# A graph network on one core: one tile of the sort's one-hots moves from VectorE to ScalarE

## The chip, the cores and the metric

The kernel runs on one core of a Trainium2 chip. The metric is the device time of one execution in microseconds (us); the median of three timed runs before the change is 8155.0 us (8152.99 to 8168.82).

## The reference, cut to what matters

The network has 12,500 nodes and 412,500 edges, and two layers of message passing. Each layer turns the 48 attributes of an edge into a small weight matrix by a two-layer perceptron, multiplies the node features of one end by it, and takes the mean of these messages over the edges of each node at the other end. Batch normalisation follows.

```python
w = relu(edge_attr @ w1 + b1) @ w2 + b2            # per edge
msg_s = einsum('ei,eij->ej', x[dst], wa) * inv     # layer 1, scalars
msg_v = einsum('ei,eij,ec->ejc', x[dst], wb, sh1)  # layer 1, vectors
out = segment_sum(msg, src, N) / counts
```

The segment sum is the hard part: edges arrive sorted by `dst`, and the messages have to be added up by `src`.

## The kernel before, in words

Edges are handled in 403 steps of 1024 (8 tiles of 128). In each layer every step does this:

- SyncE (SP) loads the edge attributes two steps ahead, and three steps ahead a window of 128 node rows and a `slot_row`.
- TensorE makes the hidden layer (`hidden_product`), ScalarE applies the relu into `hidden`; TensorE turns the window's nodes into keys (`pick_slots`, `key_product`), ScalarE copies them (`move_slots`, `move_keys`). `edge_product` j = 0 to 3 multiplies the two, VectorE's `choose` j = 0 to 3 and `join_keys` make messages of that, `message_rest_part` and `message_low_part` split them in three bfloat16 parts.
- The messages are then sorted into mail by receiver. For each of the two halves c of a step (4 tiles, `PAIRS`), `sort_messages(s, c)` multiplies four one-hot tiles of 128 x 640 with the messages. A one-hot tile compares `ramp` (0 to 639 in each row) with the edge's position `pos`; VectorE makes it in `positions(s, c)` by one `is_equal` (line 1704). ScalarE moves the sorted rows into `box` (`fill_box`), GpSimd (POOL) sends them to memory.

Layer 1 makes the one-hots of both halves on VectorE, and SP stores those of c = 1 (`store_hots`); layer 2 makes only c = 0 on VectorE and loads c = 1 (`load_hots`). After the steps of a layer the mail is read back and added up per node (`count_mail` on VectorE, `tally` on TensorE, `spread_last` on ScalarE). There ScalarE already makes one of five one-hots of 500 columns by a Square (line 1238) and a Relu (line 1242).

Each engine has a body for step s, written out by hand, and runs it in order; two steps make one turn of its loop:

- ScalarE: `fill_box(s-2, 1)`, `move_keys(s+1)`, `relu(s+1)`, `move_slots(s+2)`, in layer 2 `move_vectors(s+2)`, `fill_box(s-1, 0)`.
- VectorE: `choose` 0 and 1 of s, the rest part of s-1, `slots(s+2)`, in layer 2 `place(s+2)`, the low part of s-1, `positions(s-1, 0)`, `join_keys`, `choose` 2 and 3, `join_keys`, `factors(s+1)`, in layer 2 `edge_vectors(s+1)` (lines 1568 and 1575), in layer 1 `positions(s-1, 1)` last.
- TensorE: `edge_product` 0 and 1 of s, `sort_messages(s-2, 1)`, `key_product(s+1)`, `edge_product` 2 and 3, `hidden_product(s+1)`, `pick_slots(s+2)`, `sort_messages(s-1, 0)`.
- SP: `load_attributes(s+2)`, `load_window(s+3)`, then in layer 1 `store_hots(s-1)`, which waits for the last one-hot of that step, in layer 2 `load_hots(s)`.

Engines wait for each other by semaphores. `slots` (line 1642) needs the window and the `slot_row` landed; `choose` needs `edge_product`; `edge_product(s, 0)` needs `relu(s)` and `move_keys(s)`, and each `edge_product` needs the `choose` two before it.

Of the kernel before, what the change touches and what calls it, by code (L numbers as in the profile page):

```python
# [39 lines left out]
BF16 = mybir.dt.bfloat16  # L40
# [4 lines left out]
ACT = mybir.ActivationFunctionType  # L45
AX_X = mybir.AxisListType.X

P = 128
# [65 lines left out]
def after(eng, sem, value):  # L114

    if not isinstance(value, int) or value > 0:
        eng.wait_ge(sem, value)
# [595 lines left out]
def edge_layer(nc, a, dram, keep, total, layer):  # L713
# [18 lines left out]
    with ExitStack() as ctx:  # L732
        def sb(name, shape, dt):
            return ctx.enter_context(nc.sbuf_tensor(f"{name}_{layer}", shape, dt))
# [4 lines left out]
        def sem(name):  # L739
            return nc.alloc_semaphore(f"{name}_{layer}")  # L740

        def two(name):
            return [sem(f"{name}_even"), sem(f"{name}_odd")]
# [38 lines left out]
        M0, R0, L0, N0 = SUMMED, SUMMED + F, SUMMED + 2 * F, SUMMED + PARTS  # L782
        dest_idx = sb("dest_idx", [P, 4], U32)
        ramp = sb("ramp", [P, SLOTS * P], F16)
        number = sb("number", [P, 2, PER_CHUNK * SLOTS], F32)
        off_by = sb("off_by", [P, 2, IN_BUCKET], BF16)
        tally_sb = sb("tally_sb", [PARTS, 2, IN_BUCKET], F32)
# [79 lines left out]
        numbers_set = sem("numbers_set")  # L867
        hot_ready = sem("hot_ready")
        hot_moved = two("hot_moved")
        sorted_done = sem("sorted_done")  # L870
        boxed = sem("boxed")
        mailed = [sem(f"mailed{j}") for j in range(4)]
# [75 lines left out]
        with nc.Block() as block:  # L948
            @block.sync
            def _(sp):  # L950
# [31 lines left out]

                def store_hots(s):
                    after(sp, hot_ready, 2 * (s.n + 1))
                    sp.sem_inc(gate, 1)
                    sp.dma_start(dram["hots"][bass.ds(s.n, 1), :, :].rearrange("o p k -> p (o k)"),
                                 hot_rows[:, s.odd, :]).then_inc(hot_moved[s.odd], 16)
# [172 lines left out]
            def _(act):  # L1160
# [16 lines left out]
                def by_mail():  # L1177
                    def relu(s):
                        after(act, hid_done, s.n + 1)
                        after(act, weights_ready, PAIRS * (s.n - 1))  # L1180
                        nc.scalar.activation(hidden[:, s.odd, :], hid_ps[:, :], ACT.Relu,  # L1181
                                             bias=b1[:, :]).then_inc(hidden_ready, 1)
# [19 lines left out]
                    def fill_box(s, c):  # L1202
# [4 lines left out]
                                       sort_ps[:, 0:SLOTS * SORTED].rearrange("p (k r) -> p k r", r=SORTED)[:, :, 0:RC]  # L1207
                                       ).then_inc(boxed, 1)

                    def body(s):  # L1210
                        if s.has_prev and s.prev().has_prev:
                            fill_box(s.prev().prev(), 1)
                        if s.has_next:
                            move_keys(s.next())
                            relu(s.next())
                        if s.later(2):
                            move_slots(s.later(2))
                            if not first:
                                move_vectors(s.later(2))
                        if s.has_prev:  # L1220
                            fill_box(s.prev(), 0)
# [38 lines left out]
                            move_vectors(s)  # L1260
                    move_keys(Step(0, 0))
                    every_step(act, body)
                    for s, c in ((LAST.prev(), 1), (LAST, 0), (LAST, 1)):
                        fill_box(s, c)
                    every_bucket(act, settle)
# [63 lines left out]
            def _(pe):  # L1329
# [23 lines left out]
                def by_mail():  # L1353
# [55 lines left out]
                    def sort_messages(s, c):  # L1409
                        if first:  # L1410
                            after(pe, hot_ready, 2 * s.n + c + 1)
                        elif c == 0:
                            after(pe, hot_ready, s.n + 1)
                        else:
                            after(pe, hot_moved[s.odd], (s.half + 1) * 16)
                        after(pe, message_low, s.n + 1)
                        after(pe, numbers_set, s.n + 1)
                        after(pe, boxed, 2 * s.n + c)
                        pe.sem_inc(gate, 1)
                        for k in range(SLOTS):  # L1420
                            for t in range(PAIRS):
                                mm = nc.tensor.matmul(sort_ps[:, k * SORTED:(k + 1) * SORTED],  # L1422
                                                      one_hot[:, c * (1 + s.odd), t, k * P:(k + 1) * P],
                                                      upper[:, s.odd, c * PAIRS + t, M0:M0 + SORTED],
                                                      start=(t == 0), stop=(t == PAIRS - 1))
                        mm.then_inc(sorted_done, 1)
# [107 lines left out]
            def _(dve):  # L1534
# [51 lines left out]
                def by_mail():  # L1586
# [110 lines left out]
                    def positions(s, c):  # L1697
                        if c == 0:
                            after(dve, sorted_done, 2 * s.n - 1)
                        else:  # L1700
                            after(dve, sorted_done, 2 * (s.n - 1))
                            after(dve, hot_moved[s.odd], s.half * 16)
                        for t in range(PAIRS):
                            ins = nc.vector.tensor_scalar(one_hot[:, c * (1 + s.odd), t, :], ramp[:],  # L1704
                                                          s.cols(pos, c * PAIRS + t, 1), None, ALU.is_equal)
                        ins.then_inc(hot_ready, 1)
# [444 lines left out]
```

## Time and profile before

| | |
|---|---|
| median of the timed runs | 8155.0 us |
| the profiled execution's own time | 8165.01 us |
| its span, first to last instruction | 8163.0 us |
| TensorE matmul busy | 6957.1 us (85%) |
| VectorE (DVE) busy | 7239.0 us (89%) |
| ScalarE (ACT) busy | 3929.2 us (48%) |
| GpSimd (POOL) busy | 1773.2 us (22%) |
| mean granted TensorE clock | 0.982 of full speed |

The steps of layer 1 lie between about 770 and 3200 us, those of layer 2 between about 4390 and 7050 us of the span. Ahead of each, between them and at the end lie the ordering of the edges, the adding up of the mail and the work on nodes. A share of busy time over the whole span mixes these stages, so each is read by itself. In the rows, the name before `<-` is what an instruction writes and the names behind are what it reads; `arena` is one large buffer that holds the one-hots, the keys, the box and the mail. "x4" behind a row of the timeline means four instructions in a row that were merged.

### The profile page before, as it was taken

What the parts mean: (1) busy time and instruction counts of PE and PEld (TensorE: products, weight loads), DVE (VectorE), ACT (ScalarE), POOL (GpSimd) and SP (SyncE); (2) the same over time, 40 slices, a digit from 0 to 9 for tenths busy, and PEclk for the clock granted to TensorE, in tenths of its full rate; (3) what the DMA queues carried; (4) which work ended last, traced back from release to release, by engine and by line L of the source; (5) the groups of instructions that cost most, each with busy time, mean ns of one, the idle gap of its engine ahead of it and who ended that gap; (6) DMA issues with size and microseconds to landing.
All of it is one profiled execution on the core that took longest, in us unless ns stands there. A gap on an engine that the chain in (4) does not pass through costs nothing. (4 is left out here: it accounts for less than half of the span.)

```text
span 8163.0 us, 317467 instructions
## 1 busy us (share of the span) xinstructions
PE 6957.1 (85%) x97278; PEld 4415.8 (54%) x97278; DVE 7239.0 (89%) x22202; ACT 3929.2 (48%) x9204; POOL 1773.2 (22%) x2436
## 2 busy tenths in 40 slices
PE   1783888888888888888885999999999999888887
PEld 1311666666666665333333777777777777533332
DVE  7798999999999998787886999999999999887887
ACT  0000444444444445888881333333333333588887
POOL 0000333333333332000001333333333333200000
PEclk9999999999999999999997999999999999999999
DMA  4003555555555554222223666666666666411111
GB/s 169 2 1 138 181 186 186 186 185 181 186 187 186 186 187 159 78 80 78 78 78 115 196 196 196 196 195 196 196 196 196 196 196 196 128 46 45 46 46 43
DMA packets 633610, 1166.14 MB, mean 143 GB/s; under 512 B 312398, under 2 KB 315821, under 8 KB 632394
## 3 DMA queue, kind: packets, MB, share of 16 engines
q1 hardware_dynamic: 568205, 1020.74, 41.1%
q0 software_dynamic: 64480, 142.48, 4.9%
q14 instruction: 165, 1.35, 0.1%
q10 hardware_dynamic: 720, 0.92, 0.0%
q8 instruction: 40, 0.66, 0.0%
HBM read 729.13 MB, written 434.15 MB: 143 GB/s over the span
## 5 line engine op out<-in xcount | busy, mean ns | idle before, releaser
L1088 POOL DMA_INDIRECT mail<-arena,dest_idx x1612 | 1595.8, 990 | 3367.8 <-ACT arena L1206 3334.8
L1453 PE MATMUL weight_ps<-arena 128*85 128x500 bf16 (+1 forms) x7500 | 1865.4, 381 | 251.2 <-ACT arena L1242 160.0
L1746 DVE TENSOR_SCALAR arena<-ramp,number 128x500 bf16<-128x500 f16 x6000 | 1691.4, 347 | 385.2 <-PE weight_ps L1453 294.2
L1422 PE MATMUL sort_ps<-parts,arena 128*128 128x100 bf16 x32240 | 1727.5, 207 | 340.2 <-DVE arena L1704 298.3
L1422 PEld LDWEIGHTS sort_ps<-parts,arena 128*128 128x128 bf16 x32240 | 1537.1, 96 | 508.0 <-issue 474.1
L1704 DVE TENSOR_SCALAR arena<-ramp,pos 128x640 bf16<-128x640 f16 x4836 | 1585.5, 391 | 0.0
L1672 DVE TENSOR_TENSOR arena<-weight_ps,factor 128x240 f32<-128x240 f32 (+1 forms) x3224 | 1322.7, 441 | 215.1 <-DVE factor L1575 186.0
L1453 PEld LDWEIGHTS weight_ps<-arena 128*85 128x85 bf16 (+1 forms) x7500 | 733.9, 112 | 1361.0 <-issue 919.8
L1405 PE MATMUL weight_ps<-arena,hidden 64*128 64x120 f32 (+1 forms) x12896 | 1334.8, 319 | 95.9 <-DVE arena L1672 60.2
L1181 ACT ACTIVATE hidden<-hid_ps,b_sb 128x512 f32<-128x512 f32 x806 | 553.8, 687 | 1783.4 <-PE hid_ps L1336 1783.4
L1205 ACT COPY dest_idx<-dest 128x1 uint32 (+1 forms) x1612 | 308.7, 192 | 1921.7 <-PE sort_ps L1422 1839.9
L1680 DVE TENSOR_REDUCE parts<-arena 128x80 f32<-128x480 f32 (+1 forms) x1612 | 1180.3, 732 | 27.7
L1405 PEld LDWEIGHTS weight_ps<-arena,hidden 64*128 64x128 f32 x12896 | 975.2, 186 | 263.7 <-issue 145.1
L1238 ACT ACTIVATE off_by<-ramp,number 128x500 bf16<-128x500 f16 x1500 | 1050.3, 700 | 119.1 <-DVE number L1739 81.8
L1242 ACT ACTIVATE arena<-off_by 128x500 bf16<-128x500 bf16 x1500 | 929.7, 620 | 88.3 <-PE weight_ps L1453 22.2
L1336 PE MATMUL hid_ps<-attr,w_sb 64*64 64x512 f32 x3224 | 876.0, 620 | 0.0
L1206 ACT CAST arena<-sort_ps 128x440 bf16<-128x440 f32 (+1 forms) x1612 | 708.1, 439 | 0.0
L1390 PE MATMUL key_ps<-slot_nodes,key_w 128*64 128x24 bf16 x29016 | 601.3, 181 | 6.1 <-DMA key_w<-turned_parts 4.1
L1390 PEld LDWEIGHTS key_ps<-slot_nodes,key_w 128*64 128x64 bf16 x29016 | 525.2, 113 | 72.9 <-issue 7.3
L1940 POOL MEMSET ones_n<- 125x128 f32 x2 | 0.4, 206 | 2161.0 <-POOLq L2093 2161.0
L1197 ACT COPY arena<-key_ps 128x480 f32<-128x480 f32 (+1 forms) x806 | 420.2, 521 | 96.7 <-PE key_ps L1390 19.7
L1363 PEld LDWEIGHTS comb_ps<-at_slot,window 128*96 128x96 bf16 x806 | 96.4, 120 | 668.3 <-issue 668.3
(218 smaller groups left out, 4281.6 us busy)
## 6 DMA issues: line engine op xcount, KB each, us to landing
hots<-arena SPq DMA_DIRECT2D x403, 640.0 KB
arena<-hots SPq DMA_DIRECT2D x403, 640.0 KB
attr<-in_attr SPq DMA_DIRECT2D x1612, 96.0 KB
place_row<-place_rows SPq DMA_DIRECT2D x403, 256.0 KB
arena<-mail SPq DMA_DIRECT2D x150, 550.0 KB, 3.6
arena<-mail SPq DMA_DIRECT2D x150, 312.5 KB, 2.9
mail<-arena,dest_idx POOLq DMA_INDIRECT x1612, 3.9
window<-node SPq DMA_DIRECT2D x403, 33.0 KB
```

The costliest lines, as they stand in the source:

```text
L1088: nc.gpsimd.indirect_dma_start(mail[:, :], bass.IndirectOffsetOnAxis(dest_idx[:, 2 * s.odd + c:2 * s.odd + c + 1], 0), box[:, 2 * s.odd + ...
L1238: nc.scalar.activation(off_by[:, m % 2, :], ramp[:, 0:IN_BUCKET], ACT.Square, bias=number[:, k % 2, at:at + 1], scale=-1.0).then_inc(sprea ...
L1242: nc.scalar.activation(spread_hot[:, m % 2, BATCH - 1, :], off_by[:, m % 2, :], ACT.Relu, bias=1.0, scale=-1.0).then_inc(spread_by_act, 1)
L1336: mm = nc.tensor.matmul(hid_ps[lo:lo + HID, :], w1[lo:lo + HID, :], attr[lo:lo + HID, s.odd, :], start=True, stop=True)
L1390: mm = nc.tensor.matmul(key_ps[HID * h:HID * h + HID, o * PAIRS * NEAR:(o + 1) * PAIRS * NEAR], key_w2[:, o, :], slot_nodes[:, s.odd, h * ...
L1405: mm = nc.tensor.matmul(edge_ps[:, j % 2, h, :], hidden[rows_of, s.odd, j * P:(j + 1) * P], node_key[rows_of, s.odd, j, :], start=True, st ...
L1422: mm = nc.tensor.matmul(sort_ps[:, k * SORTED:(k + 1) * SORTED], one_hot[:, c * (1 + s.odd), t, k * P:(k + 1) * P], upper[:, s.odd, c * PA ...
L1453: mm = nc.tensor.matmul(tally_ps[0:PARTS, odd, 0:IN_BUCKET], mail_in[:, k % 3, i * BATCH + j, 0:PARTS], spread_hot[:, m % 2, j, :], start= ...
L1672: nc.vector.tensor_tensor(keyed[:, j // 2, :, j % 2, :, :], edge_ps[:, j % 2, :, :].rearrange("p h (o c) -> p h o c", c=CW), by_tile.unsqu ...
L1680: nc.vector.reduce_sum(parts[:, s.odd, :, 0:OUT].rearrange("p (h g j) o -> p h g j o", h=2, g=2)[:, :, g, :, :], keyed[:, g, :, :, :, :], ...
L1704: ins = nc.vector.tensor_scalar(one_hot[:, c * (1 + s.odd), t, :], ramp[:], s.cols(pos, c * PAIRS + t, 1), None, ALU.is_equal)
L1746: ins = nc.vector.tensor_scalar(spread_hot[:, m % 2, j, :], ramp[:, 0:IN_BUCKET], number[:, k % 2, i * BATCH + j:i * BATCH + j + 1], None, ...
```

## The change

In every step ScalarE makes the last of the four one-hot tiles of one half: c = 1 in layer 1, c = 0 in layer 2. It squares `pos - ramp` into a new buffer `step_off`, and takes `relu(1 - square)`, which is 1 where they are equal and 0 elsewhere. VectorE makes the other three. `last_hot(s-1)` stands in ScalarE's body of s between `move_keys(s+1)` and `relu(s+1)`. A new semaphore `hot_by_act` is waited for by `sort_messages` of that half and by `store_hots`.

```diff
+        step_off = sb("step_off", [P, SLOTS * P], BF16)
...
+        step_square = sem("step_square")
+        hot_by_act = sem("hot_by_act")
...
                 def store_hots(s):
                     after(sp, hot_ready, 2 * (s.n + 1))
                     sp.sem_inc(gate, 1)
+                    after(sp, hot_by_act, s.n + 1)
+                    sp.sem_inc(gate, 1)
...
+                    def last_hot(s):
+                        c = 1 if first else 0
+                        after(act, hot_by_act, s.n)
+                        nc.scalar.activation(step_off[:], ramp[:], ACT.Square,
+                                             bias=s.cols(pos, c * PAIRS + PAIRS - 1, 1), scale=-1.0
+                                             ).then_inc(step_square, 1)
+                        after(act, step_square, s.n + 1)
+                        if first:
+                            after(act, sorted_done, 2 * (s.n - 1))
+                            after(act, hot_moved[s.odd], s.half * 16)
+                        else:
+                            after(act, sorted_done, 2 * s.n - 1)
+                        nc.scalar.activation(one_hot[:, c * (1 + s.odd), PAIRS - 1, :], step_off[:], ACT.Relu,
+                                             bias=1.0, scale=-1.0).then_inc(hot_by_act, 1)
+
                     def body(s):
...
                             move_keys(s.next())
+                        if s.has_prev:
+                            last_hot(s.prev())
+                        if s.has_next:
                             relu(s.next())
...
                     every_step(act, body)
+                    last_hot(LAST)
...
                             after(pe, hot_moved[s.odd], (s.half + 1) * 16)
+                        if c == (1 if first else 0):
+                            after(pe, hot_by_act, s.n + 1)
...
-                        for t in range(PAIRS):
+                        for t in range(PAIRS - 1 if c == (1 if first else 0) else PAIRS):
```

## Rows read from the trace of the kernel before

**Rows 1.** Busy time by stretch: PE, PEld, DVE, ACT, POOL, then clock, DMA share, GB/s.

```profile
1200.00:1600.00 400.00, 348.54 (x6765) 261.05 (x6765) 395.15 (x1274) 171.26 (x469) 144.15 (x201) 1.00 0.55 186
5600.00:6000.00 400.00, 383.24 (x7124) 286.26 (x7122) 367.20 (x1036) 147.18 (x486) 135.04 (x183) 1.00 0.67 196
```

**Rows 2.** Groups by line in layer 1, 1200 to 3000 us: busy us, mean ns | idle before.

```profile
L1704 DVE TENSOR_SCALAR arena<-ramp,pos 128x640 bf16<-128x640 f16 x2397 | 761.2, 382 | 0.0
L1422 PE MATMUL sort_ps<-parts,arena 128*128 128x100 bf16 x11981 | 638.2, 207 | 219.2 <-DVE arena L1704 218.5 <-ACT arena L1206 0.8
...
L1672 DVE TENSOR_TENSOR arena<-weight_ps,factor 128x240 f32<-128x240 f32 x1198 | 455.2, 401 | 4.8 <-PE weight_ps L1405 4.7
...
L1206 ACT CAST arena<-sort_ps 128x440 bf16<-128x440 f32 x600 | 310.9, 518 | 0.0
```

**Rows 3.** VectorE's waits in the same stretch: us in total, times, longest.

```profile
DVE at_slot L1642 <- DMA slot_row<-slot_rows: 14.5, 40, 0.9
```

**Rows 4.** Timeline of one step in layer 1: start us, us, engine, line.

```profile
2004.56 0.36 SPq L986 DMA_DIRECT2D hots<-arena  x1
...
2006.70 0.56 ACT L1197 COPY arena<-key_ps 128x480 f32<-128x480 f32 x1
...
2008.17 0.35 SPq L974 DMA_DIRECT2D slot_row<-slot_rows  x1
2008.21 1.07 PE L1422 MATMUL sort_ps<-parts,arena 128*128 128x100 bf16 x20
2008.27 0.69 ACT L1181 ACTIVATE hidden<-hid_ps,b_sb 128x512 f32<-128x512 f32 x1 [1.01 <-PE hid_ps L1336]
...
2009.02 1.27 DVE L1704 TENSOR_SCALAR arena<-ramp,pos 128x640 bf16<-128x640 f16 x4
...
2009.31 0.71 PE L1405 MATMUL weight_ps<-arena,hidden 64*128 64x120 f32 x8
...
2010.20 0.40 DVE L1672 TENSOR_TENSOR arena<-weight_ps,factor 128x240 f32<-128x240 f32 x1
```

**Rows 5.** Timeline: the load of slot_row, and its use, in two steps of layer 1.

```profile
2011.30 0.23 DVE L1642 TENSOR_SCALAR at_slot<-slot_row,by_part 128x48 bf16<-128x48 bf16 x1
...
1575.52 0.35 SPq L974 DMA_DIRECT2D slot_row<-slot_rows  x1
...
1578.97 0.24 DVE L1642 TENSOR_SCALAR at_slot<-slot_row,by_part 128x48 bf16<-128x48 bf16 x1 [0.35 <-DMA slot_row<-slot_rows]
```

**Rows 6.** ScalarE's timeline where the mail of layer 1 is added up.

```profile
3503.35 0.70 ACT L1238 ACTIVATE off_by<-ramp,number 128x500 bf16<-128x500 f16 x1
3504.08 0.62 ACT L1242 ACTIVATE arena<-off_by 128x500 bf16<-128x500 bf16 x1
3504.61 0.70 ACT L1238 ACTIVATE off_by<-ramp,number 128x500 bf16<-128x500 f16 x1
```

**Rows 7.** Groups by line in layer 2, 4800 to 6600 us.

```profile
L1405 PE MATMUL weight_ps<-arena,hidden 64*128 64x160 f32 x4375 | 514.3, 341 | 49.9 <-DVE arena L1672 41.8
...
L1672 DVE TENSOR_TENSOR arena<-weight_ps,factor 128x320 f32<-128x320 f32 x1094 | 481.9, 481 | 129.0 <-DVE factor L1575 129.0
...
L1206 ACT CAST arena<-sort_ps 128x250 bf16<-128x250 f32 x547 | 197.1, 360 | 0.0
```

**Rows 8.** Timeline of layer 2, two steps.

```profile
5502.31 0.89 DVE L1672 TENSOR_TENSOR arena<-weight_ps,factor 128x320 f32<-128x320 f32 x2 [0.63 <-DVE factor L1575]
...
5502.95 0.94 PE L1405 MATMUL weight_ps<-arena,hidden 64*128 64x160 f32 x8 [0.30 <-DVE arena L1672]
...
5508.74 0.89 DVE L1672 TENSOR_TENSOR arena<-weight_ps,factor 128x320 f32<-128x320 f32 x2 [0.31 <-DVE factor L1575]
...
5509.44 0.48 ACT L1197 COPY arena<-key_ps 128x384 f32<-128x384 f32 x1
...
5511.37 0.69 ACT L1181 ACTIVATE hidden<-hid_ps,b_sb 128x512 f32<-128x512 f32 x1 [1.45 <-PE hid_ps L1336]
...
5512.00 1.06 PE L1422 MATMUL sort_ps<-parts,arena 128*128 128x100 bf16 x20
```

## The prediction

> **What bounds the kernel now.** I read the busy times by stretch first, because the change touches only the steps of the two layers. In layer 1 VectorE works 395.15 of 400 us and TensorE 348.54; in layer 2 TensorE works 383.24 and VectorE 367.20; ScalarE works 171 and 147 [rows 1]. So layer 1 is VectorE's, layer 2 is near to the limit of two engines, and ScalarE has room in both.
>
> The groups by line give the length of a step. Layer 1 has 1198 `choose` in 1800 us, four per step, so 299.5 steps of 6.01 us [rows 2]. TensorE's idle time ahead of the sort is 219.2 us, 0.73 us per step, and nearly all of it ends with VectorE's one-hots: the very tiles that the change cuts. Layer 2 has 1094 / 4 = 273.5 steps of 6.58 us. There TensorE waited for `choose` 41.8 us, 0.15 per step, and VectorE stood idle 129.0 us, 0.47 per step, behind its own `factor` [rows 7]. The timeline shows this as 0.63 and 0.31 us in alternate steps [rows 8]: no other engine ends that idle time, it is VectorE's sequencer getting through three waits, and in one step of two its loop's branch. For VectorE it is as good as work.
>
> VectorE's waits hold one thing more. In layer 1 it waited 40 times in 300 steps, 14.5 us in all, for the landing of `slot_row` [rows 3]. That small transfer is late because SP issues it in order, behind the store of the one-hots and the attributes: the store is issued at 2004.56, right after the last one-hot, and `slot_row` only at 2008.17, 3.61 us later [rows 4]. VectorE uses it at 2011.30, 3.13 us after issue, without a wait. In another step it was issued at 1575.52 and used at 1578.97, 3.45 after issue, with 0.35 of idle ahead [rows 5]: without the wait VectorE had been there at 3.10. So landings already reach past VectorE's arrival in one step of seven, and this chain starts at VectorE's last one-hot and ends in VectorE.
>
> **What the change removes.** One of VectorE's tiles per step and layer, 806 in all. A tile's own row says 382 ns [rows 2], but tiles overlap: four take 1.27 us [rows 4], so one more costs (1.27 - 0.38) / 3 = 0.297 us. I take 0.297 per step as the most that VectorE itself can give back; 0.382 would be the busy time of a tile alone. All 806 are worth 239 us if nothing else comes to bind.
>
> **What it adds.** On ScalarE a Square and a Relu of 640 columns. With 500 columns they take 0.70 and 0.62 us, the Relu starts 0.73 behind the Square, and the next one 0.53 behind the Relu, 0.09 before it ends [rows 6]. No row has 640 columns. Unchanged they would be 1.32, in proportion to the columns 1.69. Two casts of the same line, 518 ns for 440 columns and 360 ns for 250 [rows 2, 7], give 0.83 ns per column, so 0.12 more each: 0.82 + 0.03 + 0.74, less the overlap of 0.09, is 1.50 us until the next operation can start. The gap between the two could be longer than 0.03, since in layer 1 the Relu has three waits; the dearest such gap in the rows is 0.31 [rows 8].
>
> In layer 1 the pair comes behind `move_keys`, which ends at 2007.26, and can start at 2007.17. `relu(s+1)` starts at 2008.27 now, because `hidden_product` is ready only then (1.01 us idle), and would start at 2008.67: 0.40 late, ending at 2009.36 instead of 2008.96. The next `edge_product` starts at 2009.31, held until 2009.28 by the sort [rows 4]. So 0.32 of the 0.40 is covered by the sort and TensorE is 0.1 late. Half of its 0.71 later, at about 2009.8, the first `choose` could run; it stands at 2010.20 and would stand at 2009.90 after the cut. It fits by 0.1. With the gap of 0.31 it misses by 0.2 in such a step. `move_slots` and `fill_box` slide into the 0.4 of idle ahead of the box and are no later than now.
>
> In layer 2 the pair runs from 5509.83 to 5511.42. `relu(s+1)` starts at 5511.37 now, after 1.45 us of idle, and is at most 0.1 late; the sort that now waits for `hot_by_act` starts at 5512.00, 0.58 behind [rows 8]. Even at 1.69 and a gap of 0.31 it is ready by 5511.9. I take nothing for either. Behind that wait on TensorE stand the sort, then the next step's `edge_product`; they would be the ones to pay.
>
> The added wait in `store_hots` is passed at once, since ScalarE's tile is done long before VectorE's three, but SP has one instruction more in the chain above. Its cost lies between nothing and the 0.36 us of an issue [rows 4]; I take 0.03. The wait added to TensorE's sort in layer 1 stands ahead of idle time of 0.73 per step. The one pair behind the loop in each layer costs at most its own 1.5 us, 3 us in all, and VectorE's cut hides it.
>
> **Layer 1, the sum.** VectorE would come to `slots` at 3.13 - 0.30 = 2.83 us after the issue of `slot_row` instead of 3.13, while SP and the transfer keep their length. How many landings lie between 2.83 and 3.13 no row shows, as they end no wait now. The 40 waits average 0.36, so landings spread over some tenths behind 3.1; if they spread alike ahead of it, about half of them come after 2.83, and then VectorE waits some 0.25 on average. That is 0.12 per step, of which 0.05 (14.5 / 300) is paid already. With 0.03 for SP and 0.03 for late edge products, the 0.297 shrink to about 0.297 - 0.07 - 0.06 = 0.17. I take 0.16, as a late landing also pushes the next store: 0.16 x 403 = 65 us. The ends are 0 (chain and ScalarE take it all) and 120 (0.297 x 403).
>
> [...]
>
> **Layer 2, the sum.** VectorE's own step falls to 6.58 - 0.30 = 6.28 us. TensorE works 383.24 / 400 x 6.58 = 6.30 us of it. If only its waits for `choose` go, it comes down by 0.15 to 6.43; if all its idle goes, to 6.30. So TensorE is late next, and the gain lies between 0.15 (61 us) and 0.28 (113 us). I take 0.17, near the first, because the rest of TensorE's idle is put to no other engine: 69 us.
>
> **Together** 134 us. The profiled execution took 8165.01, so 8031 for one like it; the median of the runs is 10 us lower, so 8021.
>
> **Rivals.**
> - *No landing is waited for and layer 1 returns all.* For it: 260 of 300 steps show no wait. Against: the margin is unknown and waits of 0.35 exist. 120 + 69 gives 7966. [...]
> - *Both engines' limits give way.* TensorE's 0.28 of idle goes too: 239, or 7916. Against: TensorE's busy 6.30 alone leaves no more than 0.28.
> - *Layer 1 gives nothing,* because landings cluster just under 3.1 or ScalarE's late relu meets the loop's slow step. Only layer 2 pays: 8086. For it: the same 3.1 to 3.45 in the step shown.
> - *ScalarE becomes the bound of layer 1, slower.* The place is `relu(s+1)` behind the pair. `choose` at 2010.20 needs an edge product from 2009.84, so a relu from 2009.15: the pair may hold ScalarE for 1.98 us before the step is longer than now. My sum is 1.50, all upper ends together (1.69 + 0.31 - 0.09) 1.91. At 2.4 us each step is 0.42 longer, 169 us, less layer 2's 69: 8255. It decides from 1.98 us.
> - *Nothing moves,* because VectorE's cut turns into idle in both layers: 8155.
>
> **Chances.** Forecast 0.52, all of layer 1 returned 0.15, all limits give way 0.06, only layer 2 pays 0.16, nothing 0.05, slower 0.06. The forecast's own range is 7985 to 8055. For 8 in 10 I add the two neighbours up to 7955 and 8098, and leave out the cases at either end. A measurement of this kernel can tell about 0.2%, 16 us, from no change. Faster by more: 0.89; within it: 0.05; slower: 0.06.
>
> **What would show it.** VectorE's tiles in a step of layer 1 come in groups of four and three. Its waits for `slot_row` rise from 40 in 300 to 100 or more; if they don't, the chain was wrong and the gain is nearer 120. The step is 5.85 us (about 308 per 1800 us) in layer 1 and 6.41 (281) in layer 2. The Square takes 0.82 and the Relu 0.74. TensorE's waits for `choose` in layer 2 are gone and it is 98% busy. The relu's idle for `hid_ps` is gone in both layers. Wrong would be: waits of `choose` for `weight_ps` above 0.1 us per step in layer 1 (ScalarE's chain binds), or a sort in layer 2 that waits for ScalarE's new Relu.

## The result and the profile after

The changed kernel took 7941.4 us, the median of four runs (7938.42 to 7944.0), against 8158.8 us (8152.99 to 8168.82) for the kernel before on the same chip: a ratio of 0.9732, with an interval from 0.9715 to 0.9749. It is 217 us faster. The prediction was 8021 us with a range down to 7955, so the direction was right and the gain was forecast too small by 80 us, outside of the range. The profiled execution took 7938.42 us with a span of 7936.6 us, and the mean granted clock was 0.986.

The stages, read from both traces, show where the time came from. I take a layer's steps from VectorE's first `factors` to its last, and a mail stage (the adding up of the mail behind a layer's steps) from its first `number` to its last.

| stage | before, us | after, us | difference | predicted |
|---|---|---|---|---|
| steps of layer 1 | 2427.3 | 2394.3 | -33.0 | -65 |
| mail of layer 1 | 1067.5 | 1014.1 | -53.4 | 0 |
| steps of layer 2 | 2651.4 | 2507.8 | -143.6 | -69 |
| mail of layer 2 | 1054.4 | 1057.6 | +3.2 | 0 |
| the rest of the span | | | +0.4 | 0 |

So the sum was off in three places: layer 1 gave half of its term, layer 2 twice its term, and a stage that the change does not touch gave 53 us. The last two made the gain larger than forecast; layer 1 alone would have made it smaller.

The busy times of the same two stretches as in [rows 1], columns as there:

```profile
1200.00:1600.00 400.00, 349.03 (x6833) 262.70 (x6834) 378.67 (x1214) 259.28 (x606) 148.26 (x202) 1.00 0.56 188
5600.00:6000.00 400.00, 389.94 (x7539) 294.46 (x7535) 369.07 (x1028) 242.93 (x642) 144.92 (x193) 1.00 0.71 206
```

In layer 1 VectorE fell from 395.15 to 378.67 of 400 us: it is no longer full, something else holds the step now. In layer 2 it works as much as before, in more steps. ScalarE took the tiles on: it works 88 and 96 us more in the two stretches.

The groups by line of the changed kernel in layer 1, 1200 to 3000 us, which answer to [rows 2] (busy us, mean ns | idle before):

```profile
L1730 DVE TENSOR_SCALAR arena<-ramp,pos 128x640 bf16<-128x640 f16 x2121 | 678.4, 380 | 0.0
L1448 PE MATMUL sort_ps<-parts,arena 128*128 128x100 bf16 x12133 | 646.0, 206 | 74.1 <-DVE arena L1730 74.1
...
L1698 DVE TENSOR_TENSOR arena<-weight_ps,factor 128x240 f32<-128x240 f32 x1214 | 459.8, 399 | 84.1 <-PE weight_ps L1429 84.1
L1218 ACT ACTIVATE step_off<-ramp,pos 128x640 bf16<-128x640 f16 x303 | 251.7, 831 | 0.0
L1227 ACT ACTIVATE arena<-step_off 128x640 bf16<-128x640 bf16 x303 | 223.4, 737 | 34.5 <-ACT step_off L1218 29.8
```

There are 2121 tiles in 303.5 steps, seven a step, and the Square and the Relu take 0.83 and 0.74 us. The new entry is the 84.1: `choose` (now L1698) waits 0.28 us per step for its edge product, where it was 4.7 us in all before. The waits of the same stretch (total us, times, longest) answer to [rows 3]:

```profile
DVE arena L1698 <- PE weight_ps L1429: 84.1, 152, 0.6
...
DVE at_slot L1668 <- DMA slot_row<-slot_rows: 0.4, 2, 0.2
...
PE weight_ps L1429 <- ACT hidden L1186: 156.1, 303, 0.6
```

The waits for `slot_row`, which were to rise from 40 to 100 or more, fell to two. Instead the first edge product of every step waits for ScalarE's `relu`, and in half of the steps `choose` waits for the edge product. The timeline stands beside [rows 4] (start us, us, engine, line; in brackets what ended the idle time). Its first four rows are of a step in which `choose` waits, the others of the next step, in which it does not:

```profile
1999.53 0.74 ACT L1227 ACTIVATE arena<-step_off 128x640 bf16<-128x640 bf16 x1 [0.20 <-ACT step_off L1218]
...
2000.17 0.67 ACT L1186 ACTIVATE hidden<-hid_ps,b_sb 128x512 f32<-128x512 f32 x1
...
2001.25 0.71 PE L1429 MATMUL weight_ps<-arena,hidden 64*128 64x120 f32 x8 [0.62 <-ACT hidden L1186]
...
2001.88 0.41 DVE L1698 TENSOR_TENSOR arena<-weight_ps,factor 128x240 f32<-128x240 f32 x1 [0.59 <-PE weight_ps L1429]
...
2004.27 0.83 ACT L1218 ACTIVATE step_off<-ramp,pos 128x640 bf16<-128x640 f16 x1
...
2005.13 0.74 ACT L1227 ACTIVATE arena<-step_off 128x640 bf16<-128x640 bf16 x1
...
2005.34 1.06 PE L1448 MATMUL sort_ps<-parts,arena 128*128 128x100 bf16 x20
...
2005.78 0.67 ACT L1186 ACTIVATE hidden<-hid_ps,b_sb 128x512 f32<-128x512 f32 x1
...
2006.61 0.97 DVE L1730 TENSOR_SCALAR arena<-ramp,pos 128x640 bf16<-128x640 f16 x3
...
2006.81 0.71 PE L1429 MATMUL weight_ps<-arena,hidden 64*128 64x120 f32 x8 [0.41 <-ACT hidden L1186]
2007.49 0.40 DVE L1698 TENSOR_TENSOR arena<-weight_ps,factor 128x240 f32<-128x240 f32 x1
```

In the waiting step the relu ends at 2000.84, the edge product starts 0.41 us later and `choose` another 0.63 us later. In the next step the relu ends at 2006.45, and the two distances are 0.36 and 0.68. So 1.04 us lie between the relu's end and `choose`. The prediction had put the edge product right behind the relu and `choose` at half of the edge product, some 0.45 us in all. The two steps differ in ScalarE's pair: in the waiting one its Relu starts 0.20 us behind the end of the Square, in the other one 0.03. From the start of the Square to the start of `relu` the pair holds ScalarE for 1.67 us on average in the 152 steps whose `choose` waits, and for 1.51 in the others.

In layer 2 the groups and the timeline answer to [rows 7] and [rows 8]. The groups, 4800 to 6600 us:

```profile
L1429 PE MATMUL weight_ps<-arena,hidden 64*128 64x160 f32 x4624 | 518.6, 335 | 44.8 <-DVE arena L1698 24.5
L1698 DVE TENSOR_TENSOR arena<-weight_ps,factor 128x320 f32<-128x320 f32 x1156 | 508.8, 480 | 118.2 <-DVE factor L1601 82.6 <-issue 35.6
```

And VectorE's first `choose` of two steps in the timeline:

```profile
5501.07 0.89 DVE L1698 TENSOR_TENSOR arena<-weight_ps,factor 128x320 f32<-128x320 f32 x2 [0.31 <-issue]
...
5507.40 0.89 DVE L1698 TENSOR_TENSOR arena<-weight_ps,factor 128x320 f32<-128x320 f32 x2 [0.51 <-DVE factor L1601]
```

1156 / 4 = 289 steps in 1800 us are 6.23 us a step, where 6.41 was forecast. VectorE's gap behind `factor` was 0.63 and 0.31 us in alternate steps; it is 0.51 and 0.31 now.

### The profile page after: what moved, and what is told of

Its sections match the earlier page's. It is cut to its first block and busy times, and to the rows that moved or that the text cites. A ratio compares the mean times of both kernels' runs of the same rounds, so it can differ in the third digit from the quotient of the medians.

```text
span 7936.6 us, 321472 instructions
## 1 busy us (share of the span) xinstructions
PE 6822.3 (86%) x97278; PEld 4341.4 (55%) x97278; DVE 7006.9 (88%) x21396; ACT 5004.3 (63%) x10816; POOL 1802.3 (23%) x2436
## 5 line engine op out<-in xcount | busy, mean ns | idle before, releaser
L1093 POOL DMA_INDIRECT mail<-arena,dest_idx x1612 | 1624.7, 1008 | 3159.0 <-ACT arena L1211 3124.3
L1698 DVE TENSOR_TENSOR arena<-weight_ps,factor 128x240 f32<-128x240 f32 (+1 forms) x3224 | 1320.1, 440 | 289.3 <-PE weight_ps L1429 127.6
L1429 PE MATMUL weight_ps<-arena,hidden 64*128 64x120 f32 (+1 forms) x12896 | 1294.4, 315 | 266.0 <-ACT hidden L1186 203.8
L1730 DVE TENSOR_SCALAR arena<-ramp,pos 128x640 bf16<-128x640 f16 x4030 | 1353.4, 394 | 0.0
L1429 PEld LDWEIGHTS weight_ps<-arena,hidden 64*128 64x128 f32 x12896 | 948.3, 186 | 421.4 <-issue 345.7
L1218 ACT ACTIVATE step_off<-ramp,pos 128x640 bf16<-128x640 f16 x806 | 668.1, 829 | 0.0
L1227 ACT ACTIVATE arena<-step_off 128x640 bf16<-128x640 bf16 x806 | 594.1, 737 | 91.5 <-ACT step_off L1218 38.8
```

The costliest lines, as they stand in the source:

```text
L1093: nc.gpsimd.indirect_dma_start(mail[:, :], bass.IndirectOffsetOnAxis(dest_idx[:, 2 * s.odd + c:2 * s.odd + c + 1], 0), box[:, 2 * s.odd + ...
L1429: mm = nc.tensor.matmul(edge_ps[:, j % 2, h, :], hidden[rows_of, s.odd, j * P:(j + 1) * P], node_key[rows_of, s.odd, j, :], start=True, st ...
L1698: nc.vector.tensor_tensor(keyed[:, j // 2, :, j % 2, :, :], edge_ps[:, j % 2, :, :].rearrange("p h (o c) -> p h o c", c=CW), by_tile.unsqu ...
```

## The experiments

My theory after the result had four parts: (A) layer 1 is held by ScalarE's late relu and the hand-over behind it; (B) behind that stands the chain of `slot_row`, as predicted; (C) in layer 2 VectorE is the limit, and TensorE's busy time was no floor; (D) the mail stage got faster by a change of place in an engine's program, not by the change's work. The rival to A and C was that ScalarE's pair costs something in every step; the rival to D was that the new work itself speeds the mail up. These are the steps and mail stages of all runs, each from one trace; the ratio is that to the kernel before on the same chip:

| kernel | steps 1 | mail 1 | steps 2 | mail 2 | median, us | ratio to before |
|---|---|---|---|---|---|---|
| changed kernel | 2394.3 | 1014.1 | 2507.8 | 1057.6 | 7941.4 | 0.9732 |
| l1_only | 2394.5 | 1014.7 | 2627.5 | 1054.3 | 8052.1 | 0.9862 |
| l2_only | 2421.8 | 1063.6 | 2535.1 | 1052.6 | 8033.6 | 0.9840 |
| early_l1 | 2355.5 | 1013.4 | 2508.8 | 1063.5 | 7900.7 | 0.9679 |
| cut_only | 2360.7 | 1074.2 | 2508.6 | 1052.5 | 7958.6 | 0.9748 |
| early_window | 2287.4 | 1013.2 | 2508.8 | 1060.4 | 7828.7 | 0.9588 |
| cut_two | 2365.2 | 1076.7 | 2366.5 | 1053.6 | 7817.7 | 0.9575 |
| dummy_pair | 2465.1 | 1013.1 | 2651.5 | 1063.6 | 8149.6 | 0.9984 |
| shift14 | 2436.4 | 1060.9 | 2609.1 | 1053.0 | 8124.4 | 0.9950 |
| shift_act31 | 2422.1 | 1013.1 | 2650.3 | 1054.6 | 8104.9 | 0.9931 |
| place_34 | 2285.9 | 1013.6 | 2508.0 | 1056.6 | 7824.9 | 0.9583 |
| place_162 | 2286.7 | 1013.0 | 2508.5 | 1053.8 | 7823.7 | 0.9582 |
| window_before | 2380.4 | 1059.0 | 2650.2 | 1053.4 | 8109.2 | 0.9933 |

Where layer 1's code is that of the kernel before, its steps took 2421.8 to 2436.4 us (the kernel before with 2427.3, l2_only, shift14, shift_act31), so differences to the kernel before in that stage are good to some 10 us. Where layer 2's code and VectorE's gap in it are those of the kernel before, its steps took 2650.2 to 2651.5.

**One layer at a time.** l1_only is the changed kernel with the edit in layer 1 alone, l2_only with layer 2 alone:

```diff
-                        if s.has_prev:
+                        if s.has_prev and first:          # l2_only: and not first
                             last_hot(s.prev())
...
-                        if c == (1 if first else 0):
+                        if first and c == (1 if first else 0):
...
-                        for t in range(PAIRS - 1 if c == (1 if first else 0) else PAIRS):
+                        for t in range(PAIRS - 1 if first and c == (1 if first else 0) else PAIRS):
```

> The change in layer 1 alone; layer 2 is as before. Theory: layer 1's steps take about 33 us less (5.93 us each), layer 2's stay at 6.58, and the adding up of layer 1's mail, whose instructions are the same, runs without the dips of the granted clock that the kernel before shows, 53 us less: 86 us in all, about 8072. Rival: the 53 us have nothing to do with the change of layer 1 (chance, or the program's layout): then 8125, with the dips of the clock back in that stage.

> The change in layer 2 alone; layer 1 is as before. Theory: layer 2's steps take about 143 us less (6.23 us each), and the adding up of layer 1's mail has its dips of the clock as before: about 8015. Rival, the prediction's own: TensorE holds layer 2 at about 6.4 us a step, so that 60 to 113 us come, 8045 to 8100. If the adding up is free of dips here too, the dips do not hang on layer 1's steps.

l1_only has the 33 us of layer 1 and the 53 us of the mail, and besides 24 us in layer 2, where its code is that of before; for these it took 8052.1 us and not 8072. l2_only has at most 6 us in either of the first two, and 116 us in layer 2. So 24 of layer 2's 144 us come with an edit elsewhere. VectorE's timeline of l1_only in layer 2 shows them in the gap behind `factor`:

```profile
5501.92 0.89 DVE L1699 TENSOR_TENSOR arena<-weight_ps,factor 128x320 f32<-128x320 f32 x2 [0.31 <-DVE factor L1602]
...
5508.55 0.89 DVE L1699 TENSOR_TENSOR arena<-weight_ps,factor 128x320 f32<-128x320 f32 x2 [0.51 <-DVE factor L1602]
```

It is 0.51 where the kernel before has 0.63 [rows 8], 0.12 us in every second step. In l2_only it stays at 0.63, which is why that kernel took 8033.6 us and not the 8015 expected. With the gap unchanged its 116 us are 0.289 per step, what the prediction had taken for a tile (0.297).

**The pair earlier (A against its rival).** In layer 1 `last_hot` moves from behind `move_keys` to the head of ScalarE's body:

```diff
                     def body(s):
+                        if s.has_prev and first:
+                            last_hot(s.prev())
...
-                        if s.has_prev:
+                        if s.has_prev and not first:
                             last_hot(s.prev())
```

> The whole change, but in layer 1 ScalarE makes its tile at the head of its body, where it waits some 2 us for the sort, ahead of fill_box(s-2, 1), and no longer between move_keys and relu. Theory (the late relu and its hand-over through TensorE hold layer 1): the relu stands where it stood before, VectorE's waits for weight_ps fall from 84 us per 1800 to under 10, the step goes from 5.93 towards 5.65 to 5.75, 70 to 110 us less than the changed kernel, 7830 to 7870. Rival, the prediction's: the load of slot_row holds layer 1; then the step stays above 5.8, VectorE's waits for slot_row rise to 100 or more in 1800 us, and at most 50 us come.

Layer 1 gained 39 us more, and the waits of its stretch changed their kind:

```profile
DVE at_slot L1670 <- DMA slot_row<-slot_rows: 44.2, 116, 1.1
...
DVE arena L1700 <- PE weight_ps L1431: 1.5, 1, 1.5
```

The waits of `choose` went from 152 to one, and those for `slot_row` came to 116 in some 308 steps: what the prediction had forecast for the change itself. The step is 5.84 us, where the forecast was 5.85. So the late relu cost layer 1 these 39 us, which shows A; it is less than the 70 to 110 expected, and the signs of the rival all came (a step above 5.8, over 100 waits for `slot_row`, under 50 us). That speaks for B.

**VectorE's cut alone.** ScalarE makes its tile for steps 0 and 1 alone. Later steps sort with what these left in the tile, so a part of the sort is left out, and nothing later waits for ScalarE:

```diff
-                        if s.has_prev:
+                        if s.has_prev and isinstance(s.n, int) and s.n < 3:
                             last_hot(s.prev())
...
-                            after(pe, hot_by_act, s.n + 1)
+                            after(pe, hot_by_act, s.n + 1 if isinstance(s.n, int) and s.n < 2 else 2)
```

> VectorE's tile is left out in both layers and ScalarE makes it in steps 0 and 1 alone, so that later steps use stale one-hots in that tile (part of the sort is left out). It shows what VectorE's relief is worth without ScalarE's cost. Theory: layer 2 as in the changed kernel (6.23 us a step, ScalarE costs nothing there), layer 1 at 5.65 to 5.75, 70 to 110 us better than the changed kernel: 7830 to 7870. Rival (slot_row's chain holds layer 1): layer 1 stays above 5.8 and slot_row's waits rise. If layer 2 is faster than in the changed kernel by over 10 us, ScalarE's pair costs something there.

I had expected 7830 to 7870 us and it took 7958.6. Layer 2 is that of the changed kernel to 1 us (2508.6 and 2507.8), so ScalarE's pair costs nothing there. Layer 1 is 34 us shorter than in the changed kernel and like early_l1 (2360.7 and 2355.5), with 116 waits for `slot_row` of 48.3 us in all: the late pair costs 34 us, and what is left there is not ScalarE's. The mail was back at 1074 us. That the mail's gain would stay was one wrong part of the expectation; the other was 70 to 110 us for layer 1.

**The chain of slot_row (B).** early_window is early_l1 with SP's two loads in the other order in layer 1, so that `slot_row`'s group is issued ahead of the attributes; window_before is the kernel before with this edit alone:

```diff
+                        if first and s.later(3):
+                            load_window(s.later(3))
...
-                        if s.later(3):
+                        if not first and s.later(3):
```

> early_l1 with one edit more: in layer 1 SP issues the loads of the window and of slot_row ahead of those of the attributes. Theory (slot_row's landing holds layer 1 now: 44 us of waits in 1800): the small loads go out some 1.5 us earlier, the waits vanish and the step falls from 5.84 to the 5.61 that undisturbed steps show: 403 x 0.23 = up to 90 us less than early_l1, 7810 to 7840. Rival (the late landing is congestion behind the store of the one-hots, not the place in SP's queue): waits remain above 20 us in 1800 and at most 30 us come. The other rival: the attributes, now later, hold TensorE's hidden product.

> The kernel before, with only SP's order in layer 1 changed: window and slot_row ahead of the attributes. Theory: slot_row's late landings already hold part of the kernel before: its steps in layer 1 are 5.905 us where nothing disturbs and 6.01 on the mean, and they would be near 5.91 all through: up to 40 us less, 8120 to 8145. Rival (as the prediction read its 14.5 us of waits in 300 steps): 0.05 per step, 20 us at most, 8145 to 8155.

early_window's layer 1 is 68 us shorter than early_l1's, at 5.67 us a step (5.61 expected), and no wait of VectorE is left in its stretch. Its time of 7828.7 us lies in the 7810 to 7840 expected. Its `choose` group, 1200 to 3000 us:

```profile
L1702 DVE TENSOR_TENSOR arena<-weight_ps,factor 128x240 f32<-128x240 f32 x1270 | 482.8, 402 | 3.8
```

That is 317.5 steps against 303.5 in the changed kernel. window_before gives 47 us in layer 1 by itself, so the chain cost the kernel before 47 / 403 = 0.12 us per step, more than the 0.05 that its 14.5 us of waits show [rows 3]. Through which instructions the other 0.07 went I have not traced. Its 8109.2 us are below the 8120 to 8145 expected; 8 us of the gain lie in the mail stage. Against the kernel before, early_window's layer 1 returned 140 us, 0.35 per step: more than VectorE's 0.297 alone, less than that and the chain's 0.12 together.

**A second tile (C).** cut_only, and in layer 2 VectorE leaves out one tile more; no engine makes it:

```diff
-                        for t in range(PAIRS - 1 if c == (1 if first else 0) else PAIRS):
+                        for t in range(PAIRS - 1 if c == (1 if first else 0) and (first or (isinstance(s.n, int) and s.n < 2)) else
+                                       PAIRS if first else PAIRS - 2):
```

> cut_only with a second tile left out in layer 2 (VectorE makes two of four; the others are stale from the first steps; part of the sort is left out). It measures where TensorE's limit of layer 2 lies. If VectorE still bounds the changed kernel there, the step falls by up to another 0.29 from 6.23 to 5.94. The prediction's limit of TensorE, 6.30 to 6.43, is passed already; if a limit lies at 6.1, as TensorE's shortest steps of 6.13 would allow, the step stays above 6.1 and no more than 50 us come.

The step of layer 2 fell to 5.87 us, past the 5.94 expected, and far below the 6.30 that the prediction had taken as TensorE's least. It fell by 0.355 us, where a tile is 0.297; the 0.06 more were not traced. The window in layer 2 of cut_two, columns as in [rows 1]:

```profile
5600.00:6000.00 400.00, 398.13 (x7962) 304.19 (x7960) 367.46 (x1023) 164.94 (x544) 149.64 (x205) 1.00 0.76 220
```

And from its groups by line, 4800 to 6500 us:

```profile
L1428 PE MATMUL weight_ps<-arena,hidden 64*128 64x160 f32 x4632 | 471.5, 322 | 0.0
...
L1697 DVE TENSOR_TENSOR arena<-weight_ps,factor 128x320 f32<-128x320 f32 x1159 | 511.4, 482 | 118.3 <-PE weight_ps L1428 118.3
```

Before, TensorE was at 383.24 of 400 us with a step of 6.58; here it does the same matmuls in 398.13 of 400 with a step of 5.87, so its busy time of a step fell from 6.30 to 5.84 us. The edge products show how: one took 341 ns before [rows 7], 335 in the changed kernel, 322 here. So the busy time before was no floor. What stretches the matmuls was not tried, and 322 ns need not be their least.

The row of `choose` names TensorE as what ended the idle time, but the idle time is no longer than in the changed kernel. VectorE's timeline of two steps:

```profile
5503.94 0.89 DVE L1697 TENSOR_TENSOR arena<-weight_ps,factor 128x320 f32<-128x320 f32 x2 [0.51 <-PE weight_ps L1428]
...
5509.62 0.89 DVE L1697 TENSOR_TENSOR arena<-weight_ps,factor 128x320 f32<-128x320 f32 x2 [0.31 <-PE weight_ps L1428]
```

These are the same 0.51 and 0.31 us as in the changed kernel. So even here VectorE shows no wait beyond its own gap, though TensorE is nearly full, and TensorE's limit lies at 5.87 us or below. This shows C.

**The pair alone.** VectorE makes all its tiles, and ScalarE's Relu writes a buffer that nobody reads:

```diff
-                        nc.scalar.activation(one_hot[:, c * (1 + s.odd), PAIRS - 1, :], step_off[:], ACT.Relu,
+                        nc.scalar.activation(step_spare[:], step_off[:], ACT.Relu,
```

> ScalarE makes its Square and Relu as in the changed kernel, but writes the Relu to a spare tile, and VectorE makes all four tiles as before: ScalarE's cost without VectorE's relief. Theory: in layer 2 it costs nothing (6.52 to 6.58 us a step); in layer 1 the late relu costs some of the alternate steps, 0 to 0.2 us a step, as VectorE's own step of 5.905 covers part of it: 8155 to 8240, without the mail. If ScalarE's pair in layer 1 is what keeps the clock from dipping while the mail is added up, that stage takes 1014 us here too, 53 less; if VectorE's relief or the length of the steps does it, it takes 1067.

In layer 1 the pair costs 38 us (2465.1 against 2427.3), with 127 waits of `choose` for the edge product, 36.6 us in all. In layer 2 it costs nothing (2651.5 and 2651.4). The mail came at 1013 us, and by my expectation that would have meant that the pair causes its gain. shift_act31 overturned this.

**The place in the program (D).** shift14 is the kernel before with 14 small instructions of VectorE ahead of the loop of layer 2, shift_act31 the kernel before with 31 small ones of ScalarE ahead of the steps of layer 1. Both write columns that are overwritten later:

```diff
+                    if not first:
+                        for j in range(14):
+                            nc.vector.memset(rows[:, 0, 0, j:j + 1], 0.0)
...
+                    if first:
+                        for j in range(31):
+                            nc.scalar.copy(rows[:, 0, 0, j:j + 1], by_part[:, 0:1])
```

> The kernel before with 14 tiny memsets on VectorE ahead of layer 2's steps: work of under 3 us that only moves the later instructions in VectorE's program. If VectorE's loop branch in layer 2 costs 0.32 us or 0.20 us by where its instructions lie, the turning step of 6.74 us changes to 6.63 or another value (up to 24 us on the whole) and the step between stays at 6.43. If the place does not matter, both stay and the time is that of the kernel before.

> The kernel before with 31 tiny copies on ScalarE at the head of layer 1, 3 to 6 us of work, which put ScalarE's loop over layer 1's mail where the changed kernel has it in the program (31 instructions later). Nothing of the change itself is in it. Theory (the 53 us hang on where ScalarE's loop lies: its turn stalls ScalarE's own instructions, TensorE runs dry and its clock falls): the adding up of layer 1's mail takes 1014 us and not 1067, layer 2 is as before: about 8165 - 53 + 5 = 8117. Rival (it is the square and the relu themselves in layer 1's steps): that stage stays at 1067 and the time at 8165 to 8172.

shift_act31 has no one-hot of the steps on ScalarE and no cut on VectorE, and its mail takes 1013.1 us (8104.9 us in all, where 8117 was expected). The count of 31 is, by my count of the compiled program, that of the instructions by which the changed kernel's mail loop stands further down ScalarE's program. So the change's work is not needed for the gain; the place in the program is what the two kernels share. What the place does is seen where ScalarE's loop over the mail turns. The timeline of the kernel before:

```profile
3339.61 0.62 ACT L1242 ACTIVATE arena<-off_by 128x500 bf16<-128x500 bf16 x1
...
3342.51 0.71 ACT L1238 ACTIVATE off_by<-ramp,number 128x500 bf16<-128x500 f16 x1 [2.29 <-issue]
...
3345.74 0.62 ACT L1242 ACTIVATE arena<-off_by 128x500 bf16<-128x500 bf16 x1 [2.52 <-issue]
...
3346.46 2.80 PE L1453 MATMUL weight_ps<-arena 128*85 128x500 bf16 x7 [4.84 <-ACT arena L1242]
```

And the same turn in the changed kernel:

```profile
3308.65 0.62 ACT L1265 ACTIVATE arena<-off_by 128x500 bf16<-128x500 bf16 x1
...
3309.52 0.71 ACT L1261 ACTIVATE off_by<-ramp,number 128x500 bf16<-128x500 f16 x1 [0.25 <-DVE number L1765]
...
3310.98 1.23 PE L1479 MATMUL weight_ps<-arena 128*85 128x500 bf16 x5 [0.32 <-ACT arena L1265]
```

Before, ScalarE stands still twice, 2.29 and 2.52 us, and nothing in the trace ends it ("issue"). The first stall begins at the loop's branch, in each of its 11 turns; the second is the longest of its kind here. TensorE stands idle for 4.84 us here, the longest of the 11 (3.23 to 4.84, 4.05 on average), and its granted clock then falls to the lower of its two levels (1.2 GHz): seven matmuls take 2.80 us, 0.40 each, where five took 1.23, 0.25 each, in the changed kernel. Behind such a turn it recovers; the clock over whole windows shows the cost, first the kernel before, then shift_act31:

```profile
3400.00:3500.00 100.00, 88.61 (x364) 39.07 (x364) 79.84 (x292) 87.70 (x143) 0.00 (x0) 0.97 0.26 79
```

```profile
3400.00:3500.00 100.00, 92.03 (x386) 40.27 (x386) 85.19 (x311) 93.50 (x153) 0.00 (x0) 1.00 0.27 81
```

The loop turns about every 85 us, and there are 11 such falls of the clock in the stage and none in the changed kernel's, so the 53 us are 4.9 per turn. No run takes a turn's loss apart. By my estimate from these rows, TensorE's idle time is 4.05 - 0.32 = 3.7 us of it, and the seven slow matmuls 2.80 - 7 x 0.25 = 1.1 us.

The Trainium skill, page Runtime: NRT & Kernel Launch, section Instruction fetch mechanics, says that an engine holds two blocks of its program and that a taken branch to a target outside of them waits for a fetch. The stall of over 2 us right behind the branch, which 31 instructions more ahead of the loop take away, agrees with that. cut_only, whose loop stands elsewhere again, is a third case: one stall in each turn, of 4.0 to 5.8 us, and a stage of 1074 us:

```profile
3452.73 0.71 ACT L1261 ACTIVATE off_by<-ramp,number 128x500 bf16<-128x500 f16 x1 [5.06 <-issue]
```

shift14 brought the gap of VectorE in layer 2 from 0.63 to 0.41 and the layer from 2651 to 2609 us, 42 us where 24 at most were expected. Its timeline there:

```profile
5510.94 0.89 DVE L1672 TENSOR_TENSOR arena<-weight_ps,factor 128x320 f32<-128x320 f32 x2 [0.41 <-DVE factor L1575]
```

**A good place for the mail of layer 2.** Its loop turns with a stall in every kernel, and the stage takes 1053 to 1064 us. place_34 and place_162 are early_window with 34 and 162 copies of ScalarE between the two loops, in a branch that is not taken, so that they are never run:

```diff
+                    if first:
+                        for _ in range(34):               # place_162: 162
+                            nc.scalar.copy(send_idx[:, 0, 0:1], send_idx[:, 0, 1:2])
```

> early_window with 34 ScalarE instructions more in the program between the layers, in a branch that is never taken, so that the loop over layer 2's mail begins at the same multiple of 128 instructions plus 89 as layer 1's undisturbed one. Theory, if the place counts within 128: layer 2's adding up goes from 1060 to about 1010 us, and the kernel to about 7780. Rival (a longer period than 128, or no dependence on the place): it stays at 1050 to 1065, 7829.

> early_window with 162 such instructions, never run: the loop over layer 2's mail then lies exactly 1024 instructions behind layer 1's. Theory, if the place counts at any period up to 1024: layer 2's adding up takes about 1010 us, the kernel about 7780. Rival (no dependence on the place): 7829.

Neither brought what was expected: mail 2 took 1056.6 and 1053.8 us. ScalarE's turn itself became quick in both. By the records of the sequencers in the traces, its first instruction behind the branch came 2.54 to 2.76 us later in early_window, and 0.26 to 0.28 us later in both of these kernels. Then it waited for VectorE, as the timeline of place_162 shows:

```profile
6935.20 0.21 DVE L1773 TENSOR_TENSOR number<-arena 128x25 f32<-128x25 bf16 x1 [2.07 <-PE weight_ps L1487]
6935.53 0.71 ACT L1265 ACTIVATE off_by<-ramp,number 128x500 bf16<-128x500 f16 x1 [2.40 <-DVE number L1773]
```

The first row names TensorE, but the matmuls in question had ended 0.7 us before. VectorE's loop over this mail stalls at its own turn: by the same records its first instruction behind the branch comes 2.75 us or more later in every kernel but cut_two, where in the mail of layer 1 it is 0.28 to 0.30. cut_two is the other way round. It moved VectorE's loop, whose turn takes 0.27 us there at most, but ScalarE's still stalls:

```profile
6845.78 0.20 DVE L1765 TENSOR_TENSOR number<-arena 128x25 f32<-128x25 bf16 x1
...
6848.29 0.71 ACT L1261 ACTIVATE off_by<-ramp,number 128x500 bf16<-128x500 f16 x1 [2.42 <-issue]
```

Its mail 2 takes 1053.6 us as well. The two stalls run at the same time, so taking away one of them leaves the other. A kernel in which both loops of this stage turn quickly was not made, and which places are quick was not worked out.

## Why the prediction was right or wrong

- **VectorE's tile, 0.297 us: right.** Layer 2 lost 0.353 us per step (6.58 to 6.227). Of these 0.06 are the shorter gap (24 us in l1_only / 403), which leaves 0.29. l2_only, with the gap unchanged, gives 0.289, and cut_only the changed kernel's layer.
- **ScalarE's prices: right.** 0.831 and 0.737 us against 0.82 and 0.74. The gap between the two was 0.03 as taken in one half of the steps of layer 1 and 0.20 in the other.
- **Layer 1, the relu's way to `choose`: failed.** The relu was 0.39 us late in one half of the steps, as forecast, and 0.56 in the other. "It fits by 0.1" was wrong: I let the next edge product start with the relu's end and `choose` in the middle of it, about 0.45 us in all, and it was 1.04. `choose` missed in every second step (84.1 us in 303 steps), so the step came to 5.94 and not 5.85. The term of 0.03 per step for late edge products should have been 0.09: early_l1 and cut_only put it at 34 to 39 us. I had named this wait as the sign that ScalarE's chain binds. It did, with the pair at 1.67 us in those steps and not from 1.98; that limit had been worked out with the same short hand-over. With 1.04 it is 1.30 us by estimate (2010.20 - 1.04 - 0.69 - 2007.17 of [rows 4]).
- **Layer 1, the chain of `slot_row`: right, but hidden.** In the changed kernel VectorE arrived too late to meet it. With the relu out of the way it came as worked out: 116 waits, 5.84 us a step. Its size in the kernel before was underrated, 0.05 against 0.12 per step.
- **Layer 2, TensorE's 6.30 us as a floor: failed, and the largest miss.** TensorE's busy share held stretched edge products. cut_two runs at 5.87. The limit was VectorE's own work with its gap, and it returned everything: 118 us, where 69 were taken. The rival "both engines' limits give way" had the right mechanism here and got 0.06 because of that floor.
- **The turn of VectorE's loop: not priced.** I had treated the 0.63 behind `factor` as fixed work. 24 us of it went with the place of the code.
- **The mail stage, costed at nothing: failed by 53 us.** It was left out because no instruction of it changes. ScalarE's loop over the mail stands behind the layer's code in the same program, and 31 more instructions ahead of it moved it to where its turn has no stall.

Put together: -33 for -65, -120 and -24 for -69, -53 for 0. The time left the range through TensorE's false floor (75 us with the gap) and the mail stage (53 us); without the failed step in layer 1, which has the other sign, the miss would have been larger. That the direction was right is no luck, since the tile taken from VectorE gave more than half of the gain, 118 us in layer 2 alone.

The fastest version that leaves nothing out is early_window with 7828.7 us, a ratio of 0.9588 [0.9575, 0.9602]; place_34 and place_162 (7823.7 us, 0.9582 [0.9566, 0.9598]) can't be told from it.

## What to carry to other kernels

Price a hand-over between engines from rows that show it, the end of the producer to the start of the user, for each hop of the chain; "it fits by 0.1" with two unpriced hops is no cover. A busy time is a floor only if the instructions in it can't get shorter: take work off another engine and look whether their mean falls. Where a row names what ended an idle time, compare the length of that time with a run in which it was named otherwise. Where a kernel has loops, any added or removed instruction moves the loops behind it, so read the idle time at a loop's turn, in untouched stages too and on every engine: where two stall together, moving one shows nothing.

## What the runs showed of the hardware

The time of a loop's turn depends on where the loop stands in its engine's program: VectorE's gap in the turning step of layer 2 was 0.63, 0.51 or 0.41 us with the same loop body (0.63 and 0.41 in the kernel before and shift14), its turn in a mail stage took 0.3 us or 2.75 and more, and at ScalarE's turn in the mail of layer 1 there was no stall, two (2.29 and 2.52 us in the turn shown), or one of 4.0 to 5.8. Fourteen small instructions gave back 42 us in one case, thirty-one gave back 54 us in the other (1067.5 to 1013.1). Stalls of this kind on ScalarE also cost TensorE its clock: after 4.84 us idle it was granted the lower level for a while, in a stage where it is granted full speed without them.
